# A Mamba block with routed experts on one core: routing in parts, plain gathers summed by TensorE, warm-up products, another order

## What was changed

- The routing on DVE, one run of 20 dependent operations at step R0, is cut into 18 parts, each placed ahead of one product or scan of the following steps; two copies are added, and some intermediates live in PSUM. The sort, the tiles and the gathers move by a few steps with it.
- For the first six batches the experts' rows are gathered without adding, into a buffer of the expert weights; TensorE adds them to the Mamba part in PSUM with two products by the identity, and ScalarE copies the sum out. A batch is gathered every 4 steps, before every 5.
- TensorE begins with 28 products of a tile of ones by itself.
- The last batch's bias, residual and first two projections run at steps 4 and 8 of its last unit, before at 16; the sums of the last four steps' states are made in two groups of steps.
- The products with C that DVE makes in place of POOL are steps 41, 254 and 255, before 41, 251, 253 and 255.
- LEAD is 3, before 4; the clearing of the sorted buffer starts at step 8, before at 1; the first unit's second delta and du are made by POOL, before by DVE; and several pieces of TensorE's, ScalarE's and POOL's lists are at another place.

```diff
 NA, NH = 3, 10
-LEAD = 4
+LEAD = 3
 LATE = 2
+CLEAR = 8
+WARM = 28
 GATHER_ORDER = (0, 1, 2, 3, 6, 4, 5, 7)
 NW, ND = 2, 2
 SILU_SET, EXP_SET = "silu_and_others", "natural_log_exp_and_others"
-C_ON_DVE = (41,) + (LAST - 5, LAST - 3, LAST - 1)
+C_ON_DVE = (41, LAST - 2, LAST - 1)
...
-F0 = R0 + 26
-G0 = F0 + 7 * NTILE // 2 + 13
+F0 = R0 + 29
+G0 = F0 + 7 * NTILE // 2 + 14
...
-    return G0 + 5 * GATHER_ORDER.index(b)
+    return G0 + 4 * GATHER_ORDER.index(b)
...
-        return s0 + NSTEP + (11, 12, 12, 12, 10, 13, 14, 11)[k]
-    return s0 + (16, 16, 17, NSTEP + 6, 16, NSTEP + 6, NSTEP + 6, 17)[k]
+        return s0 + NSTEP + (11, 12, 12, 12, 10, 13, 13, 11)[k]
+    return s0 + (8, 8, 17, 22, 4, 22, 22, 17)[k]
...
+        def rows_of(b):
+
+            return gu_w[:, b % 2, :, :].rearrange("p a c -> p (a c)")[:, 0:KB * H].rearrange("p (k h) -> p k h", h=H)
...
-                if 1 <= m and KB * (m - 1) < NTILE:
-                    clear_sorted(KB * (m - 1))
+                if CLEAR <= m and KB * (m - CLEAR) < NTILE:
+                    clear_sorted(KB * (m - CLEAR))
...
-                if s == NSTEP - 2 and u % 2 == 1:
-                    b = u // 2
-                    e.wait_ge(out_xn, 16 * (b + 1))
-                    if b >= 1:
-                        e.wait_ge(pe_base, b)
-                    e.dma_start(x_in[:, :, :], by_batch(x, b)).then_inc(in_base, 16)
-                    e.dma_start(xn_in[:, :, :], by_batch(xn_d, b)).then_inc(in_base, 16)
+                for b in range(NB):
+                    if NSTEP * (2 * b + 1) + (NSTEP - 2 if b < NB - 1 else -2) == m:
+                        e.wait_ge(out_xn, 16 * (b + 1))
+                        if b >= 1:
+                            e.wait_ge(pe_base, b)
+                        e.dma_start(x_in[:, :, :], by_batch(x, b)).then_inc(in_base, 16)
+                        e.dma_start(xn_in[:, :, :], by_batch(xn_d, b)).then_inc(in_base, 16)
...
-                    if R0 + 2 + 20 * c // 8 == m:
+                    if R0 + 6 + 20 * c // 8 == m:
...
-                        e.wait_ge(in_gather[b % 2], 64 * (b // 2 + 1))
+                        e.wait_ge(act_fin, b + 1)
...
-            def sum_states(u, p, rh):
+            def sum_states(u, p, rh, groups=(0, 1)):
 
                 m = NSTEP * u + 4 * p
                 if m and p % 2 == 0 and rh == 0:
                     e.wait_ge(act_D, 2 * u + p // 2)
-                wait_c(e, m + 2 + rh)
+                wait_c(e, m + 2 * groups[-1] + rh)
                 for r in range(RH):
-                    for w in range(2):
+                    for w in groups:
                         c = (2 * p + w) % 4
                         i = e.matmul(Y[c * DD:(c + 1) * DD, :], sel, hs[:, (m + 2 * w + rh) % NH, r * L:(r + 1) * L],
                                      start=False, stop=(rh == 1 and r == RH - 1), skip_group_check=True)
-                if rh:
+                if rh and groups[-1]:
...
+            def final_mm(b):
+
+                if b:
+                    e.wait_ge(act_fin, b)
+                else:
+                    e.wait_ge(act_ys, NTILE)
+                    e.wait_ge(act_up, NTILE)
+                e.wait_ge(in_attn[b % 2], 16 * (b // 2 + 1))
+                e.matmul(M[:, :], ident, attn_in[:, b % 2, :, :].rearrange("p k h -> p (k h)"), start=True, stop=False)
+                e.wait_ge(in_gather[b % 2], 64 * (b // 2 + 1))
+                e.matmul(M[:, :], ident, rows_of(b).rearrange("p k h -> p (k h)"),
+                         start=False, stop=True).then_inc(pe_fin, 1)
...
+            e.wait_ge(dve_const, 1)
+            for _ in range(WARM):
+                e.matmul(F[:, 0:P], ones[:, :], ones[:, :], start=True, stop=True)
...
+                for v in fronts(m, -11):
+                    x_proj(v)
+                for c in norms(m, 4):
+                    turn_xn(c)
+                if m >= 8 and m - 8 < LAST - 4 and (m - 8) % 4 == 0:
...
-                for c in norms(m, 4):
-                    turn_xn(c)
...
-                if m >= 9 and m - 9 < LAST and (m - 9) % 4 == 0:
+                if m >= 9 and m - 9 < LAST - 4 and (m - 9) % 4 == 0:
                     u2, s2 = divmod(m - 9, NSTEP)
                     sum_states(u2, s2 // 4, 1)
-                for v in fronts(m, -11):
-                    x_proj(v)
+                for b in range(NB):
+                    if out_step(b, 4) == m:
+                        bias_mm(b)
+                        residual_mm(b)
...
+                for b in turns(m, -17):
+                    turn_x(b)
+                for w in range(2):
+                    if m == LAST + 2 + 2 * w:
+                        for rh in range(RH):
+                            sum_states(UNITS - 1, 3, rh, (w,))
...
+                for b in gathers(m, 6):
+                    if b < NB - LATE:
+                        final_mm(b)
                 for c in norms(m, 5):
                     router(c)
-                if m == R0:
+                if m == R0 + 3:
                     e.wait_ge(dve_route, N_ONE)
                     e.matmul(M[:, 0:256], tri, scratch(0), start=True, stop=True)
                     e.matmul(M[:, 256:512], ones[:, :], scratch(0), start=True, stop=True).then_inc(pe_route, 1)
                 if m == F0 + 5:
-                    e.wait_ge(dve_route, N_PREFIX)
+                    e.wait_ge(dve_route, N_TILE_EXPERT)
...
+                for c in norms(m, 6):
+                    keep_logits(c)
...
+                for b in gathers(m, 7):
+                    if b < NB - LATE:
+                        e.wait_ge(pe_fin, b + 1)
+                        e.copy(attn_in[:, b % 2, :, :].rearrange("p k h -> p (k h)"), M[:, :]).then_inc(act_fin, 1)
...
-                for v in fronts(m, -8):
+                for v in fronts(m, -7):
                     table(EXP_SET)
                     softplus(v, 1)
                 for c in norms(m, 1):
                     norm_one(c)
-                for b in turns(m, -19):
+                for b in turns(m, -20):
...
+            def route(part):
+
+
+                one, val, pref, tmp = (scratch(i) for i in range(4))
+                rank, cum = M[:, 0:256], M[:, 256:512]
+                ntile, end_p, first, end = M[:, 0:E], M[:, E:2 * E], M[:, 2 * E:3 * E], small[:, 0:E]
+                te = th_f[:, :, :].rearrange("p a c -> p (a c)")[:, 0:NTILE * E]
                 ke, ek = "p (k e) -> p k e", "p (e k) -> p e k"
                 best, low = small[:, 0:32], small[:, 32:64]
-                e.wait_ge(act_logits, NB)
-                e.tensor_reduce(best, logits[:, :, :], AX_X, ALU.max).then_inc(dve_route, 1)
-                e.wait_ge(dve_route, 1)
-                e.wait_ge(act_route, 2)
-                e.tensor_tensor(val.rearrange(ke, e=E), M[:, 0:256].rearrange(ke, e=E),
-                                best.unsqueeze(2).broadcast_to([P, NBLK, E]), ALU.is_ge).then_inc(dve_route, 1)
-                e.wait_ge(dve_route, 2)
-                rank = M[:, 0:256].rearrange(ke, e=E)
-                e.scalar_tensor_tensor(rank, val.rearrange(ke, e=E), -float(E), M[:, 256:512].rearrange(ke, e=E),
-                                       ALU.mult, ALU.add).then_inc(dve_route, 1)
-                e.wait_ge(dve_route, 3)
-                e.tensor_reduce(low, rank, AX_X, ALU.min).then_inc(dve_route, 1)
-                e.wait_ge(dve_route, 4)
-                e.tensor_tensor(one.rearrange("p (e k) -> p k e", e=E), rank,
-                                low.unsqueeze(2).broadcast_to([P, NBLK, E]), ALU.is_equal).then_inc(dve_route, 1)
-                e.wait_ge(pe_route, 1)
-                e.tensor_tensor_scan(cum, cst[:, C_NOTFIRST:C_NOTFIRST + 256], M[:, 256:512], 0.0,
-                                     ALU.mult, ALU.add).then_inc(dve_route, 1)
-                e.wait_ge(dve_route, 6)
-                e.tensor_tensor(pref, M[:, 0:256], cum, ALU.add).then_inc(dve_route, 1)
-                e.wait_ge(dve_route, 7)
-                e.tensor_tensor(pref, pref, M[:, 256:512], ALU.subtract).then_inc(dve_route, 1)
-                e.wait_ge(dve_route, 8)
-                total = cum.rearrange(ek, e=E)[:, :, NBLK - 1:NBLK].broadcast_to([P, E, NBLK])
-                thr = cst[:, C_THR:C_THR + NBLK].unsqueeze(1).broadcast_to([P, E, NBLK])
-                e.tensor_tensor(tmp.rearrange(ek, e=E), total, thr, ALU.is_gt).then_inc(dve_route, 1)
-                e.wait_ge(dve_route, 9)
-                ntile, end, first = small[:, 0:E], small[:, E:2 * E], small[:, 2 * E:3 * E]
-                e.tensor_reduce(ntile, tmp.rearrange(ek, e=E), AX_X, ALU.add).then_inc(dve_route, 1)
-                e.wait_ge(dve_route, 10)
-                e.tensor_tensor_scan(end, ones[:, 0:E], ntile, 0.0, ALU.mult, ALU.add).then_inc(dve_route, 1)
-                e.wait_ge(dve_route, 11)
-                e.tensor_tensor(first, end, ntile, ALU.subtract).then_inc(dve_route, 1)
-                e.wait_ge(dve_route, 12)
```

(180 more changed lines are left out.)

47 lines of the change are left out of this document (9 added, 38 removed).

## The computation

```python
xn = _layernorm(x)
# Mamba, for each direction (forward, backward), on layernorm(xn) with gain and bias:
xi, z = split(x @ in_w.T)
xi = silu(causal_conv(xi, conv_w) + conv_b)
dt, Bm, Cm = split(xi @ x_w.T, [8, 24])
delta = softplus(dt @ dt_w.T + dt_b)
def step(h, inp):                       # over 512 tokens, h is 256 x 16
    dA = exp(d_t[..., None] * A)
    h = h * dA + (d_t * u_t)[..., None] * B_t[:, None, :]
    y = einsum('bdn,bn->bd', h, C_t)
y = (ys + xi * Dp) * silu(z)
out = concatenate([out_f, out_b]) @ combine_w.T + combine_b + xn
# experts:
routing_indices = argmax(xn @ router_w.T)
for e in range(8):                      # only the tokens routed to e
    out = out + mask_e * (silu(xn @ gate_w[e].T) * (xn @ up_w[e].T)) @ down_w[e].T
```

## Where the time went without the edit

| what | value |
|---|---|
| time, median of 3 runs | 995.46 us (993.8 to 995.51) |
| the profiled execution's own time | 996.43 us |
| its span | 994.3 us |
| DVE busy | 889.1 us (89%) |
| PE busy | 822.7 us (83%) |
| POOL busy | 817.0 us (82%) |
| ACT busy | 701.4 us (71%) |
| mean granted TensorE clock | 0.892 |

### Its profile

The page is one execution under the profiler, slowest core; times in us unless marked ns, Lnnn a source line. Parts: engine busy times, 40 slices in busy tenths (PEclk is TensorE's granted clock), DMA queues, the critical chain, the costliest instruction groups (busy, mean ns, idle before and its releaser), DMA issues.

```text
span 994.3 us, 10532 instructions
## 1 busy us (share of the span) xinstructions
PE 822.7 (83%) x2923; PEld 326.5 (33%) x2923; DVE 889.1 (89%) x622; ACT 701.4 (71%) x1167; POOL 817.0 (82%) x451
## 2 busy tenths in 40 slices
PE   5769886876869998989998998989998987676666
PEld 2223321132233543435343533435343321213112
DVE  4788979997899898999999897999989999895996
ACT  3877864746659789787998788788998584574440
POOL 0258767999999879897998878898888999999992
PEclk9778977797988999989999998989898897787779
DMA  6576262333273527464464626454453634634300
GB/s 193 155 200 177 54 183 54 143 88 92 102 187 138 131 65 217 117 192 112 148 173 144 138 76 202 121 173 128 142 151 85 156 59 124 141 115 95 69 1 11
DMA packets 93996, 125.54 MB, mean 126 GB/s; under 512 B 8042, under 2 KB 65771, under 8 KB 89843
## 3 DMA queue, kind: packets, MB, share of 16 engines
q1 hardware_dynamic: 88464, 120.15, 43.5%
q0 software_dynamic: 4736, 4.20, 2.1%
q10 hardware_dynamic: 738, 0.53, 0.2%
HBM read 77.53 MB, written 14.29 MB: 92 GB/s over the span
## 4 chain that ended last, share of the span: by engine, by line
PE 34%; POOL 29%; issue 17%; ACT 12%; DVE 3%; DMA 3%; SPq 1%; POOLq 0%; ACTq 0%; DVEq 0%
POOL hs L1250 18%; PE y L575 9%; PE front L513 6%; PE in_b L551 4%; POOL attn_in L1240 4%; POOL sorted_tokens L1221 3%; ACT dA L862 3%; ACT L871 3%; PE moe L696 2%; PE front L544 2%; PE front L526 2%; POOL yg L1212 2%; PE front L608 2%; PE moe L649 2%; PE moe L654 1%
## 5 line engine op out<-in xcount | busy, mean ns | idle before, releaser
L1250 POOL TENSOR_TENSOR hs<-hs,C_rep 128x1024 f32<-128x1024 f32 x252 | 595.4, 2416 | 123.0 <-DVE hs L1053 76.7
L862 ACT ACTIVATE dA<-delta_rep,A_sb 128x511 f32<-128x511 f32 x512 | 335.1, 715 | 66.3 <-DMA delta_rep<-tmpA 38.4
L1036 DVE TENSOR_TENSOR in_b<-in_b,B_rep 128x1024 f32<-128x1024 f32 x256 | 300.2, 1218 | 68.1 <-PE in_b L551 63.4
L575 PE MATMUL y<-hs,cst 128*32 128x512 f32 x1024 | 283.5, 681 | 46.7 <-POOL hs L1250 24.1
L1053 DVE TENSOR_TENSOR_SCAN hs<-dA,in_b 128x1024 f32<-128x1024 f32 x128 | 285.1, 2268 | 4.9 <-PE y L575 4.9
L1055 DVE TENSOR_TENSOR_SCAN hs<-dA,in_b 128x1024 f32<-128x1024 f32 x128 | 285.1, 2268 | 2.9 <-PE y L575 2.7
L551 PE MATMUL in_b<-du,cst 128*128 128x512 f32 x256 | 147.9, 662 | 24.7 <-DVE hs L1055 22.1
L513 PE MATMUL front<-xpad,w_in 128*128 128x512 f32 x248 | 124.9, 629 | 5.3 <-ACT zs L799 2.1
L575 PEld LDWEIGHTS y<-hs,cst 128*32 128x32 f32 x1024 | 53.5, 119 | 228.3 <-issue 177.7
L871 ACT ACT_TABLE_LOAD x73 | 93.7, 1283 | 14.1 <-PE moe L696 5.0
L544 PE MATMUL front<-dbc,w_dt 8*128 8x512 f32 x62 | 43.8, 792 | 37.3 <-ACT tmpB L825 19.4
(11 more groups left out here) (129 smaller groups left out, 771.6 us busy)
## 6 DMA issues: line engine op xcount, KB each, us to landing
delta_rep<-tmpA SPq DMA_DIRECT2D x126, 256.0 KB, 4.5
B_rep<-dbc_scratch SPq DMA_DIRECT2D x16, 1024.0 KB, 5.1
C_rep<-dbc_scratch SPq DMA_DIRECT2D x16, 1024.0 KB, 7.4
gu_w<-in_gate_up SPq DMA_DIRECT2D x39, 384.0 KB, 3.4
dn_w<-in_down SPq DMA_DIRECT2D x39, 192.0 KB, 2.5
xs<-sorted_tokens SPq DMA_DIRECT2D x39, 64.0 KB, 3.3
sorted_ffn<-ys SPq DMA_DIRECT2D x39, 64.0 KB, 1.6
sorted_tokens<-up_f SPq DMA_DIRECT2D x9, 256.0 KB, 4.1
```

What stands on the lines that cost most here:

```text
L575: i = e.matmul(Y[c * DD:(c + 1) * DD, :], sel, hs[:, (m + 2 * w + rh) % NH, r * L:(r + 1) * L], start=False, stop=(rh == 1 and r == RH - 1 ...
L862: i = e.activation(dA[:, m // 2 % NA, r * L + 1:(r + 1) * L], src, ACT.Exp, scale=A_sb[:, d, 2 * p + jj, r:r + 1])
L1036: e.tensor_tensor(to, in_b[:, 2 + 2 * odd, :].unsqueeze(1).broadcast_to([P, RH, L]), by, ALU.mult).then_inc(dve_mult, 1)
L1250: e.tensor_tensor(hs[:, m % NH, :], hs[:, m % NH, :], C_rep[:, u % 2, RH * rh:RH * rh + RH, :].rearrange("p r t -> p (r t)"), ALU.mult).th ...
```

## Expected

The prediction took DVE, busy 889.1 of 994.3 us, to bound the kernel. Gains of 10 + 3 + 3.6 + 2 + 4 + 2.5 = 25 us, less 2 us allowed, gave 972 us, 8 in 10 between 957 and 989.

## Timing with the edit

Change in run time: -2.6%.

The changed kernel takes 969.5 us (median of 4 runs, 966.56 to 972.98) against 995.0 us: 0.9742 of the time before, 95% interval 0.9724 to 0.9761. It is 25.5 us faster, where 23 were forecast. Two of the four runs took 972.05 and 972.98 us, at a mean granted TensorE clock of 0.909 and 0.910, and two 966.56 and 966.95 us, at 0.920 and 0.922; the profile is of the first, a longer one.

A forecast was written before the change was run, and what follows sets the result against it.

The forecast's parts named there:

- The gathers: Late in the scans, 24 plain gathers save POOL 14 us; 10 us counted, since its backlog is partly buffered.
- The last step's products with C on DVE: At the end, DVE's 6.20 us product beside a busy POOL moves to POOL, saving about 4 us of delay.
- The order of the lists and the lead: In the middle, new TensorE and ScalarE order and lead 3 could move 63.4 us of waits either way; 2 us allowed against.
- the warm products: At the start, products of ones warm the idle TensorE, saving about 3 us of the chain to the first scan.
- delta and du: Taking the second half's delta and du off DVE saves 2.72 us for du and about 0.9 for delta: 3.6 us.
- Routing in parts: Cutting the routing hides DVE's waits between its dependent operations, less two added copies: an estimated 2 us.
- The last sums: At the end, only a quarter of the 5.32 us sums stays behind the last product; one more DVE product: 2.5 us.

## Review

### Why the prediction was right in size, and where its sum was wrong

The main cause of the 25.5 us is in two places. In the profiles of before and after, 24.0 us apart, 11.5 us are gained by step 36 (the start and the routing) and 10.0 us between steps 198 and 254, where POOL gathers the experts' rows and is behind; the long middle from step 36 to 198 gives 1.8 us and the end 0.8. What it costs to undo one part alone in the changed kernel (969.5 us): adding gathers every 5 steps, 11.3 us (980.77 us); the old order of the lists with a lead of 4, 10.6 us (980.15 us); the whole old start, 7.2 us (976.73 us); the routing in one piece, 3.6 us (973.15 us, hardly clear of the spread). By the ratios to the kernel before on the same chip these are 10.5, 8.4, 6.4 and 3.9 us. They add up to 29 to 33 us for a change of 25.5, so they overlap and are not shares of it. That the forecast, 25 us of gains less an allowance of 2, came within 3 us of the total is in part luck: one term was much too large, one effect was missing, and the overlap was not in it.

- **The gathers: 10 us forecast, 11.3 measured, with their spacing.** The step was that POOL is behind late in the scans and that a plain gather costs it about 0.6 us less. A gather went from 1549 to 957 ns. What it does to the end is one chain: POOL late with a unit's gate, ScalarE's copy of z behind it (8.61 us), TensorE's bias product behind that (7.35 us), the spread of du behind that in TensorE's list, and DVE idle for 9.94 us. In the changed kernel that wait is 0.74 us. With the adding gathers put back it was 8.45 us, and 0.74 us with plain gathers and the old order of the lists. How much of the 11.3 us comes from moving the batches from 5 to 4 steps apart is open.
- **The last step's products with C on DVE: 4 us forecast, nothing by itself.** The reading of the row was right: DVE's product took 6.20 us beside a busy POOL. The Trainium skill, in "SBUF — State Buffer", section "SBUF: two separate sides", says that a DVE operation with two SBUF inputs and a GpSimd operation that reads SBUF take one shared pair of ports as an exclusive lock; the trace agrees, as the same product takes 1.29 us when POOL is idle. But POOL was still busy there because of its backlog from the gathers. With plain gathers, putting DVE's products back left the time at 969.17 us. With adding gathers (the kernel before with the products of ones, the later clearing and the new placement of DVE's products, 986.17 us against 995.91) the stretch from step 250 to 254 got 7.6 us shorter. The two terms were forecast as a sum, and they share one cause.
- **The order of the lists and the lead: a loss of 2 us allowed for, none found, and 8 to 11 us to lose by going back.** This is the step that failed. The prediction took the 63.4 us that DVE waits for the spread of du as something that the new order could move either way, and rated it as a small loss. With the old order and lead put back into the changed kernel, that wait rose from 53.6 to 68.1 us and the time to 980.15 us. The lead alone gave 3.0 us, within the spread of the runs. Yet this is not a gain over the kernel before: the one wait at the gathers fell by 9.2 us (9.94 to 0.74), and the others add up to 53.5 us before and 52.9 after; between 172 and 750 us DVE waits 36.4 us before, 32.8 after, and 43.1 with the old order in the changed kernel. So the new order keeps the other parts of the change from costing more. Which of them the old order clashes with is not settled; the tiles and the gathers stand 3 to 4 steps later than before.
- **The start: 3 for the warm products and 3.6 for delta and du forecast, 7.2 us for the whole start measured, the clears included.** The sum comes near; its makeup is not shown. The warm products did what was forecast (3.70 us for eight records instead of 6.57, first scan 4 us earlier), and yet without them alone the kernel took 969.83 us, which is no measurable loss. The 3.6 us for delta and du were too much at their place: they left DVE, but its next two small operations, the shift of the normalization, then took 2.73 us beside POOL's product, where they had taken 0.27, and from the start of the first scan to that of the third it is 10.4 us before and 9.3 after: 1.1 us gained. Their effect on the whole was not tried alone. The forecast had no term for the clears of the sorted buffer, which stood in SyncE's list ahead of the store of the first normalized batch: ScalarE waited 6.15 us for it in the kernel before and 1.84 us in the changed one. With the early clearing alone the kernel took 970.36 us, also within the spread. At step 12 the changed kernel led by 12.7 us, where 6.6 were forecast for the start; the old order and lead alone put that scan back by 7.0 us, so part of the lead is theirs.
- **Routing in parts: 2 us forecast, 3.6 measured.** The waits inside the piece are 2.6 us. The interval of the run just touches that of the changed kernel.
- **The last sums: 2.5 us forecast, 0.8 us read.** From the start of scan 254 to the end it is 15.4 us before and 14.6 after. With DVE's products with C as before and the new sums it is 13.7, so the sums give 1.7 us and DVE's second product takes 0.9 of them back. The prediction expected only a quarter of the sums behind the last product; DVE still waited 2.6 us for them there (4.3 before), about half of their 5.43 us. They stand in TensorE's list behind the sums of the steps before and behind output products, which kept it busy until 959.5 us.

Profiles of one and the same program came 4.5 us apart by step 36, so the 11.5 us read there are good to no better than that; from step 36 to 198 the same two profiles moved apart by 0.2 us only. The 8.9 us that the changed kernel loses over these steps with the old order are far more, and the times of the runs bear them out.

### What to carry to other kernels

When the bounding engine waits, follow its wait back through every in-order list: here four engines stood in one chain, and 0.6 us saved on each of 24 gathers, with the gathers one step closer together, gave some 11 us. Don't add up repairs that answer to one cause; an operation that is slow only beside a busy neighbour costs nothing once the neighbour is relieved. A gain seen at one place has to be looked for in the time: the first scan came 4 us earlier by the products of ones, and without them the kernel was no slower by more than its spread. An operation moved off an engine can leave its delay to the next one in the list. And what a part costs to undo in the changed kernel is not what it gained over the kernel before: the old order cost 8 to 11 us there, and the stretch where it costs most had gained 1.8 us.

### What was unexpected of the hardware

- TensorE's first eight records took 6.57 us in the kernel before and 6.18 us in the changed kernel without the products of ones, and with them 3.70. The Trainium skill, in "TensorE: Matmul & The Clock Gate", section "What's actually happening", says that an idle TensorE stands at 1.2 GHz, half of its full clock, until it has been busy for a while; the record times agree. The granted clock of the profile reads 1.00 there in the kernels before and after, so that column doesn't show this slow start; the spacing of the matmuls does.
- An indirect gather that adds holds POOL for 1549 ns, one that only copies for 957 to 965 ns, for the same 128 rows.
- Two small operations of DVE (128x28, the shift of the normalization) took 0.27 us together when POOL's product had ended before them, and 2.73 us beside one.
- Between step 0 and step 36 the profiled executions of one and the same program came 4.5 us apart, and the changed kernel's runs spread over 6.4 us (966.56 to 972.98), those of the kernel before over 1.7 us (993.8 to 995.51) here and over up to 4.9 us (993.03 to 997.95) on another chip.
